# A layer norm shared out over ACT and Pool instead of DVE, in a pipelined two-layer kernel

## Chip, cores and metric

One core of a Trainium2 chip. The time is device microseconds of one execution; the kernel before takes 376.11 us (median of 3 runs, 375.54 to 376.51).

## What is computed

Eight sequences of 256 tokens, width 256, go through two layers. The first is an adapter with a layer norm, then a feed-forward part with quantized activations and weights and a convolution over the tokens; the second is another adapter with a layer norm, then a router and 16 experts, four to a token. The norm that the change touches is the first adapter's:

```python
h = relu(hidden @ w1 + b1)
x = hidden + h @ w2 + b2
mean = jnp.mean(x, axis=-1, keepdims=True)
var = jnp.mean(jnp.square(x - mean), axis=-1, keepdims=True)
normed = (x - mean) * rsqrt(var + LN_EPS)
y = normed * gamma[id] + beta[id]
# then, in the feed-forward part: quantization of y for each token
scale = 127.0 / clip(max(abs(y), axis=-1), 1e-05)
q = clip(round(y * scale), -128, 127) / scale
```

## The kernel before

A sequence b is one unit of work: TB = 2 tiles of 128 tokens by D = 256, all in float32 but for the integers of the quantized products, which are bfloat16. Each engine has its own program, written out by hand as a loop over i in which every stage stands for a sequence at some distance: i for the first adapter, i-1 and i-2 for the convolution and its SiLU, i-2 and i-3 for the second product of the feed-forward part, i-3 to i-5 for the second adapter, its norm and the router. `run(stage, b, part)` calls a stage where 0 <= b < 8. Engines follow each other by semaphores alone, and each engine's queue is in order, so these written orders set all of the timing. After the loop (from about 215 us) 79 expert tiles follow, then the sums.

The first adapter of sequence b, with its lines:

- PE `adapter0_hidden` (L573): p_a <- w1b, xTb. It waits for `s_deq`, that is for ACT to have read the last use of the bank p_a by sequence b-1. ACT `adapter0_relu` (L916) writes hT. PE `adapter0_out` (L583) adds the input and the second product in p_a.
- DVE `adapter0_stats` (L1127): bn_stats from p_a, then mean and variance in mv_a. POOL `rstd` (L490 to L493): adds epsilon and raises to -0.5.
- DVE `adapter0_norm` (L1133 to L1141): four SCALAR_TENSOR_TENSOR of 128x256 (L1114: subtract the mean, times gamma, from p_a; L1118: times rstd, plus beta), the maximum (L1140) and three small operations for the scales.
- ACT `adapter0_round` (L922) to za, PE `adapter0_quant` (L592, transposes in p_a), ACT `adapter0_integers` (L930) to qT, PE `token_scales` (L602), ACT `token_scales` (L937) to deq_bc.

The feed-forward part works on four pairs p of channel blocks: PE `up_pair(b, p)` (L610) to the bank p_pair, two banks in turn; DVE `dequant_pair` (L1143) to gb; for p = 0, 1, 2 ACT `conv_centre` (L884) and DVE `conv_sides` (L1159, four SCALAR_TENSOR_TENSOR at L1166 and L1171 whose tensors all lie in SBUF) make the convolution in cb; for p = 3 PE `conv_pair` (L624) makes it in p_pair, twelve matmuls. ACT `silu` (L897) follows; for p = 3 it reads p_pair, and `up_pair` of the next pass, p = 1, waits for it (`s_silu`, L616). DVE `hidden_scales` (L1175), ACT `hidden_round` and `hidden_integers`, PE `quant_by_channel` and `ffn_out` and DVE `hidden_residual` (L1183) finish the layer. The second adapter is PE `adapter1_in`, ACT `adapter1_x`, PE `adapter1_hidden`, ACT `adapter1_relu`, PE `adapter1_out`, with POOL `residual_and_bias` (L495 to L502, two 128x256 TENSOR_TENSOR to x1b) and DVE `adapter1_stats` and `adapter1_norm`. ACT copies xfT for the router (`normed_by_width`) and four copies of each normed row (`normed_rows`). DVE `keep_logits` (L1202) keeps the router's products.

The orders around the change are the loops at L518 (POOL), L753 (PE), L1029 (ACT) and L1428 (DVE). Pass i of PE holds adapter0_quant(i-1), so it lies beside pass i-1 of the others. SP loads weights of sequence b when `s_ya` and `s_q1` have reached b-1 (L345, L346).

## Time and profile before

| | |
|---|---|
| median of 3 runs | 376.11 us |
| profiled execution | 375.78 us |
| its span, first to last instruction | 374.0 us |
| busy: PE, DVE, ACT, POOL | 320.1, 275.2, 203.0, 180.1 us |
| mean granted clock of PE | 0.903 |

Busy time is given in us of the span; a matmul's end is modelled, so PE's is an upper value. A timeline row has the start, the time until the last of its instructions ended, the engine, the line, the operation, the tile written and those read, and their number; idle time before it and what ended that stand in brackets. Instructions of one engine overlap a little, so the cost of one in a row of many is the distance between starts.

### The profile page before, as it was taken

Reading aid. Unit: us, or ns where it says so; the run is one execution under the profiler, and the core shown is the slowest. Engines: PE = TensorE matmul, PEld = TensorE weight load, DVE = VectorE, ACT = ScalarE, POOL = GpSimd, SP = SyncE. Lnnn points to the kernel's source line nnn. Section 1 sums busy time; section 2 is a strip of 40 time slices with the busy share of each in tenths; the row PEclk is TensorE's granted clock in tenths of the full one; section 3 lists DMA queues with packets and bytes.
Section 4 is the critical chain, followed back from the end, with each engine's and each line's share of the span. In section 5 each row is a group of like instructions: output and inputs, shape, how many; then the busy total and the mean of one; then the engine's idle time right before and its main releaser. Section 6 shows DMA issues by size and latency. Waiting matters only on the chain.

```text
span 374.0 us, 7276 instructions
## 1 busy us (share of the span) xinstructions
PE 320.1 (86%) x1821; PEld 247.9 (66%) x1821; DVE 275.2 (74%) x913; ACT 203.0 (54%) x403; POOL 180.1 (48%) x224
## 2 busy tenths in 40 slices
PE   8773979999999777997584678999999999999995
PEld 3441657786868566776463466878888888888742
DVE  1279599999999999989975845784365556555696
ACT  1247586858787854899254347655543434343301
POOL 4320001131312014778487527777777777776630
PEclk9555799999999895998798659999999999999999
DMA  8614458544766202535172275797875554679796
GB/s 263 162 31 119 118 89 250 161 138 117 227 139 197 43 0 67 119 96 131 42 153 104 72 197 161 218 230 196 272 240 164 152 159 132 196 217 362 259 361 224
DMA packets 56120, 61.52 MB, mean 165 GB/s; under 512 B 10755, under 2 KB 51214, under 8 KB 56081
## 3 DMA queue, kind: packets, MB, share of 16 engines
q1 hardware_dynamic: 46400, 40.78, 41.9%
q0 software_dynamic: 6864, 16.86, 12.5%
q10 hardware_dynamic: 2816, 3.42, 2.8%
q8 instruction: 16, 0.26, 0.3%
q14 instruction: 24, 0.19, 0.2%
HBM read 39.85 MB, written 23.15 MB: 168 GB/s over the span
## 4 chain that ended last, share of the span: by engine, by line
PE 42%; DVE 42%; issue 6%; POOL 3%; DMA 3%; ACT 2%; SPq 1%; DVEq 0%; POOLq 0%; ACTq 0%
PE p_tok L796 18%; PE p_tok L818 9%; DVE cb L1166 5%; DVE q L1180 5%; PE p_pair L787 5%; DVE gb L1155 4%; DVE cb L1171 4%; POOL sent L513 2%; DMA w2b<-in_l_w2b 2%; DVE ya L1118 2%; DVE ya L1114 2%; DVE bn_a L1106 1%; DVE q L1140 1%; DVE bn_c L1106 1%; DVE yk L1114 1%
## 5 line engine op out<-in xcount | busy, mean ns | idle before, releaser
L796 PE MATMUL p_tok<-gate_up,x1T 128*128 x316 | 82.6, 384 | 0.1
L513 POOL DMA_INDIRECT sent<-rows,dest x64 | 64.1, 1002 | 27.7 <-issue 18.0
L1388 DVE SCALAR_TENSOR_TENSOR ya<-zk,act,p_tok 128x128 f32<-128x128 f32 x79 | 27.4, 347 | 50.5 <-ACT zk L996 50.0
L796 PEld LDWEIGHTS p_tok<-gate_up,x1T 128*128 128x128 f32 x316 | 54.7, 193 | 4.9 <-issue 0.7
L818 PE MATMUL p_tok<-down,za 128*128 x158 | 48.0, 386 | 0.0
L874 ACT ACTIVATE x1T<-p_pair 128x256 f32<-128x256 f32 x79 | 30.3, 383 | 32.5 <-PE p_pair L787 31.9
L996 ACT ACTIVATE zk<-p_tok 128x128 f32<-128x128 f32 x79 | 22.0, 278 | 35.8 <-PE p_tok L796 35.8
L546 POOL DMA_INDIRECT done<-zb,home x31 | 31.1, 1004 | 10.9 <-issue 5.2
L787 PE MATMUL p_pair<-ident,act 128*128 128x128 f32 x158 | 30.9, 279 | 3.6 <-DMA act<-sent 3.6
L787 PEld LDWEIGHTS p_pair<-ident,act 128*128 128x128 f32 x158 | 22.3, 144 | 12.2 <-issue 4.3
L818 PEld LDWEIGHTS p_tok<-down,za 128*128 128x128 f32 x158 | 23.8, 191 | 6.6 <-issue 0.8
L893 ACT ACTIVATE cb<-gb,convs 128x256 f32<-128x256 f32 x48 | 26.1, 594 | 3.6 <-DVE gb L1155 3.2
L492 POOL TENSOR_SCALAR rstd_c<-mv_c 128x2 f32<-128x2 f32 x8 | 2.6, 323 | 50.9 <-DVE mv_c L1109 50.9
L492 POOL TENSOR_SCALAR rstd_a<-mv_a 128x2 f32<-128x2 f32 x8 | 2.7, 331 | 48.5 <-DVE mv_a L1109 48.5
L1155 DVE TENSOR_TENSOR gb<-p_pair,deq_bc 128x512 f32<-128x512 f32 x32 | 21.7, 678 | 4.4 <-PE p_pair L620 4.4
L1166 DVE SCALAR_TENSOR_TENSOR cb<-gb,convs,cb 128x256 f32<-128x256 f32 x48 | 23.1, 521 | 0.0
L631 PE MATMUL p_pair<-gb,diag 128*128 128x256 f32 x96 | 22.4, 383 | 0.0
L620 PE MATMUL p_pair<-qT,ternary 128*128 128x256 bf16 x128 | 21.5, 301 | 1.0 <-ACT act L910 0.9
L1171 DVE SCALAR_TENSOR_TENSOR cb<-gb,convs,cb 128x256 f32<-128x256 f32 x48 | 22.4, 506 | 0.0
L501 POOL TENSOR_TENSOR x1b<-xs,bup 128x256 f32<-128x256 f32 x16 | 12.7, 814 | 18.7 <-DVE xs L1186 18.5
L913 ACT ACTIVATE act<-cb 128x512 f32<-128x512 f32 x24 | 15.0, 626 | 10.5 <-DVE cb L1171 10.4
L1180 DVE TENSOR_REDUCE q<-p_tok 128x1 f32<-128x1024 f32 x16 | 19.4, 1213 | 0.7 <-PE p_tok L646 0.7
(247 smaller groups left out, 735.1 us busy)
## 6 DMA issues: line engine op xcount, KB each, us to landing
act<-sent SPq DMA_DIRECT2D x79, 129.0 KB, 2.5
gate_up<-in_gate_upT SPq DMA_DIRECT2D x4, 1024.0 KB, 6.7
rows<-done SPq DMA_DIRECT2D x8, 512.0 KB, 7.2
sent<-pad SPq DMA_DIRECT2D x17, 129.0 KB
ga<-in_l_gamma SPq DMA_DIRECT2D x16, 128.0 KB, 4.7
be<-in_l_beta SPq DMA_DIRECT2D x16, 128.0 KB, 5.1
down<-in_downT SPq DMA_DIRECT2D x4, 512.0 KB, 7.8
xTb<-in_xT SPq DMA_DIRECT2D x7, 256.0 KB, 2.9
```

Source lines behind the costliest of these rows:

```text
L513: pool.indirect_dma_start(out=sent[:, :], in_=rows[:, t % RT, c, :], in_offset=None, out_offset=bass.IndirectOffsetOnAxis(ap=dest[:, t, c: ...
L546: pool.indirect_dma_start(out=done[:, :], in_=yr[n % YR], in_offset=None, out_offset=bass.IndirectOffsetOnAxis(ap=home[:, n % YR:n % YR + ...
L787: ins = pe.transpose(p_pair[n % 2][:, k * P:(k + 1) * P], xr[n % XR][:, k * P:(k + 1) * P], ident[:])
L796: ins = pe.matmul(p_tok[:, n % 2 * 512:n % 2 * 512 + 2 * HI], xTe[n % 2][:, k, :], gate_up[:, bass.ds(e, 1), k, :], start=k == 0, stop=k = ...
L818: pe.matmul(y_place(n), hTe[n % 2], down[:, bass.ds(e, 1), :], start=True, stop=True).then_inc(e_y, 1)
L874: return act.activation(o, i_, ACT.Copy)
L893: ins = act.activation(cb[m % 2][:, c, :], gb[m % 2][:, c, 1:S + 1], ACT.Identity, bias=convs[:, ch, 3:4], scale=convs[:, ch, 1:2])
L1155: dve.tensor_tensor(gb[m % 2][:, :, 1:S + 1], p_pair[m % 2][:, :].rearrange("p (c t) -> p c t", c=2), deq_bc[b % 2][:].rearrange("p (a t) ...
L1166: marks.append(mark(dve.scalar_tensor_tensor(cb[m % 2][:, c, :], gb[m % 2][:, c, 0:S], convs[:, ch, 0:1], cb[m % 2][:, c, :], ALU.mult, AL ...
L1171: ins = dve.scalar_tensor_tensor(cb[m % 2][:, c, :], gb[m % 2][:, c, 2:S + 2], convs[:, ch, 2:3], cb[m % 2][:, c, :], ALU.mult, ALU.add)
L1180: link(dve.tensor_reduce(q[:, 0, :], p_tok[:, j * F:(j + 1) * F], AX_X, ALU.max, apply_absolute_value=True))
L1388: dve.scalar_tensor_tensor(he[n % 2], sg[n % 2], xr[n % XR][:, D + 1:D + 2], p_tok[:, n % 2 * 512 + HI:n % 2 * 512 + 2 * HI], ALU.mult, AL ...
```

## The change

For sequences 2 to 7 the norm is computed as (x * rstd - mean * rstd) * gamma + beta. POOL computes -mean * rstd (shift_a), ACT centres and scales from p_a to ya, POOL multiplies by gamma and adds beta, 128x256 at a time, and DVE keeps the statistics, the maximum and the scales, in a stage of their own. Sequences 0 and 1 keep DVE's norm. The written orders of PE, ACT and DVE change as shown.

```diff
--- before.py
+++ after.py
@@ -58,6 +58,7 @@
     TILES = (TOP_K * TOK + E * (P - 1)) // P
     LATE = TILES - EARLY
     BATCH = 8
+    OWN_NORM = 2
     XR, YR, BACK = 14, 24, 8
     assert EARLY % BATCH == 0 and EARLY <= YR
 
@@ -114,6 +115,7 @@
         bn_a = sb("bn_a", [P, TB, 6])
         mv_a = sb("mv_a", [P, TB, 2])
         rstd_a = sb("rstd_a", [P, TB])
+        shift_a = sb("shift_a", [P, TB])
         q1 = sb("q1", [P, 4, TB])
         za = sb("za", [P, TB, D])
         qT = [sb(f"qT{n}", [P, DK, S], BF16) for n in range(2)]
@@ -216,6 +218,7 @@
         PE_SUMS = (NB - 3, NB - 2, NB - 1)
 
 
+        s_centred = sem("s_centred"); s_affine = sem("s_affine")
         s_const = sem("s_const"); s_ones = sem("s_ones"); s_ident = sem("s_ident"); s_iota = sem("s_iota")
         s_w1 = sem("s_w1"); s_w2 = sem("s_w2"); s_small = sem("s_small"); s_conv_w = sem("s_conv_w"); s_ew = sem("s_ew")
         s_x = [sem(f"s_in{n}") for n in range(2)]
@@ -443,8 +446,8 @@
         def _(pool):
             chain = [0]
 
-            def link(ins):
-                chain[0] += 1
+            def link(ins, steps=1):
+                chain[0] += steps
                 ins.then_inc(s_pool, 1)
                 pool.wait_ge(s_pool, chain[0])
 
@@ -492,6 +495,30 @@
                 link(pool.tensor_scalar(out_[:], mv[:, :, 1], LN_EPS, None, ALU.add))
                 pool.tensor_tensor(out_[:], out_[:], half[:, 0:TB], op=ALU.pow).then_inc(signal, 1)
 
+            def centre_terms(b):
+                if b < OWN_NORM:
+                    rstd(b, mv_a, rstd_a, s_mva, s_rsa)
+                    return
+                pool.wait_ge(s_mva, b + 1)
+                pool.tensor_scalar(shift_a[:], mv_a[:, :, 0], -1.0, None, ALU.mult).then_inc(s_pool, 1)
+                link(pool.tensor_scalar(rstd_a[:], mv_a[:, :, 1], LN_EPS, None, ALU.add), 2)
+                link(pool.tensor_tensor(rstd_a[:], rstd_a[:], half[:, 0:TB], op=ALU.pow))
+                pool.tensor_tensor(shift_a[:], shift_a[:], rstd_a[:], op=ALU.mult).then_inc(s_rsa, 1)
+
+            def adapter0_affine(b):
+                if b < OWN_NORM:
+                    return
+                pool.wait_ge(s_n0[b % 2], N_N0 * seq(b))
+                pool.wait_ge(s_centred, b - OWN_NORM + 1)
+                for j in range(TB):
+                    ins = pool.tensor_tensor(ya[:, j, :], ya[:, j, :], ga0[b % 2][:], op=ALU.mult)
+                    ins.then_inc(s_pool, 1)
+                chain[0] += TB
+                pool.wait_ge(s_pool, chain[0])
+                for j in range(TB):
+                    ins = pool.tensor_tensor(ya[:, j, :], ya[:, j, :], be0[b % 2][:], op=ALU.add)
+                ins.then_inc(s_affine, 1)
+
             def residual_and_bias(b):
                 pool.wait_ge(s_x1, TB * (b + 1))
                 pool.wait_ge(s_p1[b % 2], N_P1 * seq(b))
@@ -524,7 +551,8 @@
                 run(rstd, i - 4, mv_c, rstd_c, s_mvc, s_rsc)
                 run_group(send, i - 6, 2)
                 run_group(send, i - 7, 5)
-                run(rstd, i, mv_a, rstd_a, s_mva, s_rsa)
+                run(centre_terms, i)
+                run(adapter0_affine, i)
             send(1, 0)
             residual_and_bias(NB - 2)
             send(1, 1)
@@ -763,15 +791,15 @@
                 run(logits, i - 5)
                 run(hidden_by_token, i - 3, 0)
                 run(up_pair, i - 2, 2)
+                run(hidden_by_token, i - 3, 1)
+                run(adapter1_in, i - 4)
                 run(adapter0_quant, i - 1)
-                run(hidden_by_token, i - 3, 1)
-                run(token_scales, i - 1)
-                run(adapter1_in, i - 4)
                 run(up_pair, i - 2, 3)
-                run(adapter0_hidden, i)
                 run(adapter1_hidden, i - 4)
                 run(quant_by_channel, i - 3, 0)
+                run(token_scales, i - 1)
                 run(adapter1_out, i - 4)
+                run(adapter0_hidden, i)
                 run(up_pair, i - 1, 0)
             tile_expert = {}
 
@@ -918,6 +946,16 @@
                 if b:
                     act.wait_ge(s_ya, b)
                 act.activation(hT[0:A0, :], p_ad(b)[0:A0, 0:S], ACT.Relu, bias=b1b[b % 2][:, 0:1]).then_inc(s_hr, 1)
+
+            def adapter0_centre(b):
+                if b < OWN_NORM:
+                    return
+                act.wait_ge(s_rsa, b + 1)
+                act.wait_ge(s_za, TB * b)
+                for j in range(TB):
+                    ins = act.activation(ya[:, j, :], p_ad(b)[:, j * D:(j + 1) * D], ACT.Identity,
+                                         bias=shift_a[:, j:j + 1], scale=rstd_a[:, j:j + 1])
+                ins.then_inc(s_centred, 1)
 
             def adapter0_round(b):
                 act.wait_ge(s_q1, b + 1)
@@ -1038,18 +1076,19 @@
                     weight_integers(1, w2f, ternary2)
                 run(hidden_integers, i - 3, 1)
                 run(silu, i - 2, 2)
+                run(adapter0_centre, i)
                 run(silu, i - 2, 3)
                 run(normed_by_width, i - 4)
                 run(conv_centre, i - 1, 0)
-                run(adapter0_round, i)
                 run(conv_centre, i - 1, 1)
-                run(adapter0_integers, i)
                 run_group(scores, i - 4)
                 run(silu, i - 1, 0)
-                run(token_scales, i)
                 run(adapter1_x, i - 3)
+                run(adapter0_round, i)
                 run(hidden_round, i - 2, 0)
                 run(adapter1_relu, i - 3)
+                run(adapter0_integers, i)
+                run(token_scales, i)
             normed_rows(NB - 2, 0)
             normed_rows(NB - 2, 1)
             x_copy(0)
@@ -1135,8 +1174,13 @@
                 dve.wait_ge(s_n0[b % 2], N_N0 * seq(b))
                 if b:
                     dve.wait_ge(s_za, TB * b)
+                link(norm(p_ad(b), ya, ya, mv_a, rstd_a, ga0[b % 2], be0[b % 2]))
+
+            def adapter0_scales(b):
+                if b >= OWN_NORM:
+                    dve.wait_ge(s_affine, b - OWN_NORM + 1)
+                if b:
                     dve.wait_ge(s_rbT, b)
-                link(norm(p_ad(b), ya, ya, mv_a, rstd_a, ga0[b % 2], be0[b % 2]))
                 link(dve.tensor_reduce(q1[:, 0, :], ya[:], AX_X, ALU.max, apply_absolute_value=True))
                 scales(q1, wmean[:, 0:1], s_q1)
 
@@ -1415,11 +1459,13 @@
             adapter0_stats(0)
             weight_clip(0, w1f)
             adapter0_norm(0)
+            adapter0_scales(0)
             adapter0_stats(1)
             weight_sum(1, w2f)
             weight_mean(1)
             dequant_pair(0, 0)
             adapter0_norm(1)
+            adapter0_scales(1)
             dequant_pair(0, 1)
             conv_sides(0, 0)
             conv_sides(0, 1)
@@ -1444,11 +1490,11 @@
                 run(dequant_pair, i - 1, 0)
                 if i - 5 < ROUTE[EARLY_GROUPS - 1][1]:
                     run_group(destinations, i - 5)
-                run(adapter0_norm, i)
                 run(hidden_residual, i - 3, 1)
                 run(dequant_pair, i - 1, 1)
                 run(conv_sides, i - 1, 0)
                 run(keep_logits, i - 4)
+                run(adapter0_scales, i)
                 run(hidden_scales, i - 2, 0)
                 run(dequant_pair, i - 1, 2)
                 run(conv_sides, i - 1, 1)
```

## Rows read from the trace of the kernel before

**Rows 1.** Windows, us: busy PE, PEld, DVE, ACT, POOL; PEclk, DMA share, GB/s.

```profile
79.50:97.80 18.30, 17.18 (x123) 14.02 (x121) 17.92 (x48) 14.82 (x26) 3.68 (x6) 1.00 0.48 131
```

**Rows 2.** Timeline of DVE: start, us, line, operation, tiles; sequences 2, 4 and 5.

```profile
44.04 0.76 DVE L1106 BATCH_NORM_STATS2 bn_a<-p_a 128x6 f32<-128x256 f32 x2
...
51.35 1.22 DVE L1180 TENSOR_REDUCE q<-p_tok 128x1 f32<-128x1024 f32 x1
...
79.40 0.86 DVE L1114 SCALAR_TENSOR_TENSOR ya<-p_a,mv_a,ga 128x256 f32<-128x256 f32 x2
...
81.22 0.69 DVE L1140 TENSOR_REDUCE q<-ya 128x2 f32<-128x512 f32 x1
...
82.36 0.47 DVE L1186 SCALAR_TENSOR_TENSOR xs<-p_tok,q,xs 128x256 f32<-128x256 f32 x1
...
83.33 1.45 DVE L1166 SCALAR_TENSOR_TENSOR cb<-gb,convs,cb 128x256 f32<-128x256 f32 x2
...
85.50 0.18 DVE L1204 COPY lg<-p_c 128x32 f32<-128x32 f32 x1
85.60 1.21 DVE L1180 TENSOR_REDUCE q<-p_tok 128x1 f32<-128x1024 f32 x1
...
87.82 0.87 DVE L1166 SCALAR_TENSOR_TENSOR cb<-gb,convs,cb 128x256 f32<-128x256 f32 x2
...
89.40 1.22 DVE L1180 TENSOR_REDUCE q<-p_tok 128x1 f32<-128x1024 f32 x1
...
94.14 0.75 DVE L1106 BATCH_NORM_STATS2 bn_a<-p_a 128x6 f32<-128x256 f32 x2
...
97.76 0.47 DVE L1114 SCALAR_TENSOR_TENSOR ya<-p_a,mv_a,ga 128x256 f32<-128x256 f32 x1
```

**Rows 3.** Timeline of POOL in the same stretch.

```profile
82.90 1.60 POOL L501 TENSOR_TENSOR x1b<-xs,bup 128x256 f32<-128x256 f32 x2 [4.99 <-DVE xs L1186]
...
95.26 0.22 POOL L492 TENSOR_SCALAR rstd_a<-mv_a 128x2 f32<-128x2 f32 x1 [1.27 <-DVE mv_a L1109]
95.57 0.70 POOL L493 TENSOR_TENSOR rstd_a<-rstd_a,half 128x2 f32<-128x2 f32 x1
```

**Rows 4.** One line, L501: duration in ns, min/median/max.

```profile
L501 POOL TENSOR_TENSOR x1b<-xs,bup x16: 714/732/987, 64.6 to 206.8; 128x256 f32<-128x256 f32 x16
```

**Rows 5.** Timeline of ACT, sequence 4 to 5; idle before in brackets.

```profile
79.24 0.84 ACT L910 ACTIVATE act<-p_pair,convs 128x256 f32<-128x256 f32 x2 [1.10 <-PE p_pair L631]
...
80.45 1.09 ACT L893 ACTIVATE cb<-gb,convs 128x256 f32<-128x256 f32 x2
...
84.45 0.57 ACT L934 ACTIVATE qT<-p_a 128x512 bf16<-128x512 int16 x1
...
87.35 1.11 ACT L949 ACTIVATE zb<-p_tok,q 128x1024 f32<-128x1024 f32 x1 [0.27 <-DVE q L1125]
88.99 0.47 ACT L966 ACTIVATE zk<-p_c,bdn 128x256 f32<-128x256 f32 x1 [0.53 <-PE p_c L681]
...
90.35 0.46 ACT L920 ACTIVATE hT<-p_a,b1b 64x256 f32<-64x256 f32 x1
...
95.96 0.62 ACT L913 ACTIVATE act<-cb 128x512 f32<-128x512 f32 x1
```

**Rows 6.** Timeline of PE in the same stretch.

```profile
85.08 0.43 PE L607 MATMUL p_a<-ident,q 128*128 128x128 f32 x2 [0.37 <-ACT qT L934]
...
86.81 1.08 PE L579 MATMUL p_a<-xTb,w1b 128*64 128x256 f32 x4
...
89.52 0.70 PE L689 MATMUL p_c<-x1b,ident 128*128 128x256 f32 x2
...
91.35 0.60 PE L620 MATMUL p_pair<-qT,ternary 128*128 128x256 bf16 x4
```

**Rows 7.** Windows around a fall of the granted clock; columns as in rows 1.

```profile
123.60:127.10 3.50, 1.41 (x6) 0.87 (x7) 3.46 (x9) 3.42 (x5) 0.00 (x0) 1.00 0.39 63
127.10:130.50 3.40, 3.40 (x16) 2.67 (x15) 3.12 (x15) 2.14 (x5) 0.00 (x0) 0.50 0.00 0
```

## The prediction

> **What bounds the kernel now.** I read the stretch of the busy table first. While a first-adapter norm is in the pipeline, DVE is busy 17.92 of 18.30 us, PE 17.18, ACT 14.82 and POOL 3.68 [rows 1]. DVE's timeline then gives the period: the norm of sequence 4 starts at 79.40 and that of 5 at 97.76, so a full pass takes 18.36 us, and no row between them shows idle time [rows 2]. DVE sets this pace, and the change takes work from it. So the question is not whether DVE gets less to do (it does), but what it waits for afterwards, since every queue here is strictly in order.
>
> I call a pass "i" where adapter0_stats(i) is in it, and count from the start of that stats (94.14 for i=5). Before, DVE goes: stats, residual, norm of adapter 1 and one dequant in 3.62 (94.14 to 97.76), adapter 0's norm 1.82 (79.40 to 81.22), its maximum and scales 1.14 (81.22 to 82.36), residual and dequant 0.97 (to 83.33). conv_sides(i-1,0) so starts at 7.55. From its end at 85.50 to the next stats at 94.14 are 8.64 [rows 2].
>
> **The change, part by part.**
>
> *Taken from DVE*: four SCALAR_TENSOR_TENSOR, 1.82 us a sequence, six sequences: 10.9 us if nothing else moved.
>
> *Added to POOL, small ops*: the shift's multiply, and the multiply by rstd. POOL today issues a 128x2 op and the next 0.31 later; the pow takes 0.70 [rows 3]. No row shows a 128x2 multiply of two tensors on POOL: between 0.22 and 0.70; I take 0.25, as the extra in 0.70 looks like the pow. With the 0.2 of the shift, rstd and shift are ready 2.75 after the stats began, against 2.13 (94.14 to 96.27).
>
> *Added to ACT*: adapter0_centre, two 128x256 ACTIVATE from PSUM with bias and scale from SBUF. Bounds: 0.84 for two (the pair that reads PSUM with one operand from SBUF) and 1.09 (cb, with both) [rows 5]. I take 1.0, nearer to the form with both. In the old places ACT had 1.10 idle just there, waiting for PE's convolution [rows 5], so taken alone this would be free.
>
> *Added to POOL, large ops*: four 128x256 TENSOR_TENSOR a sequence at 0.73 [rows 4], with one wait between: 3.0 us, which start when the centring ends. POOL has the room. But its two x1b ops (82.90 to 84.50) stretch the DVE ops beside them: cb takes 1.45 for two, where it takes 0.87 elsewhere, and the whole of conv_sides 2.17 instead of 1.58 (87.82 to 89.40) [rows 2, 3]. So 0.59 for two POOL ops, the first of which hardly met them: about 0.48 for each POOL op that falls between DVE ops with both inputs in SBUF. The Trainium skill, "SBUF — State Buffer", section "Who interferes with whom", says that such a DVE op and a POOL op that reads SBUF lock each other out for the whole instruction. The stretched rows agree in kind, but show 0.48 and less, not the 0.73 of a whole POOL op; what the whole length would do is a rival below.
>
> *Moved*: on DVE the scales go behind conv_sides(i-1,0) and keep_logits. On ACT conv_centre(i-1,1) goes ahead of adapter0_round, and adapter0_integers and token_scales go to the end, behind hidden_round(i-2,0) and adapter1_relu. On PE both transposes of adapter 0 go later, and adapter0_hidden(i+1) goes from before adapter1_hidden to behind adapter1_out. SP's queue moves nowhere, but its wait on q1 before a load for sequence i+2 is met later; that load is needed a pass later, so I give it nothing. The bound if this cover went is one exposed load of some 3 us.
>
> *What is late next.* In the gap that the norm leaves, DVE finds residual(i-3,1), which waits for PE's second ffn_out, then up_pair(i-1,1), which can't write its bank before silu(i-2,3) has read it. That silu now stands behind the centring. Then conv_sides(i-1,0) needs conv_centre(i-1,0). The chain from stats: 2.75 for rstd, 1.0 centring, silu and xfT copy 1.21 (79.24 to 80.45), conv_centre 1.09 [rows 5], with gaps 6.2 at the least. So DVE, which could start conv_sides at 4.6 (3.62 and 0.97), starts at 6.2 or later.
>
> The affine ops run from the end of centring to 3.0 after it; conv_sides starts 2.35 after it. So the fourth op meets it (0.35), and x1b's two, next in POOL's queue, as well (0.48 each): 1.3 in all, 0.7 more than now.
>
> *The loop between two relus.* In the new orders one chain closes on itself, for a pass with every stage:
> - ACT from relu(i) to silu(i-2,2): 90.35 to 95.96, 5.61; that silu 0.52; centring 1.0; silu and xfT copy 1.21; conv_centre 1.09: 9.43 [rows 5]
> - DVE: conv_sides 1.58 and 1.3 of collision, keep_logits 0.10, scales 1.14, hidden_scales until ACT can start on it 1.75 (85.60 to 87.35): 5.87 [rows 2, 5]
> - ACT: hidden_round 1.0, adapter1_relu 0.37, integers 0.57: 1.94 (1.11, 0.47 and 0.57 less overlap) [rows 5]
> - PE: token_scales 0.25 (0.43 less overlap), adapter1_out 1.83 (89.52 to 91.35), adapter0_hidden 1.05 [rows 6], with semaphore gaps over the whole loop 0.25: 3.4.
>
> That is 20.6 against 18.36: **+2.2** for pass 5. Before, relu(i+1) didn't hang on integers or adapter1_out, which is why this loop didn't bind.
>
> The other passes, from the same durations:
> - *Pass 2*: stats 44.04, hidden_scales 51.35 [rows 2], 7.31 apart. New: rstd 2.75, centring 1.0, silu 0.73, conv_centre 1.09 with gaps 5.9, conv_sides 1.58 and 0.7 (no x1b yet), scales 1.14: 9.3. **+2.0**, all through DVE's own queue.
> - *Pass 3*: adapter 1's norm isn't there yet, so conv_sides started about 1.7 earlier than 7.55; the new chain, without the xfT copy, gives about the same start. Collision 0.7 more and scales 1.14: 1.7, a little less than the sum. And the next stats is late: from hidden_scales to stats the new chain takes 1.75, 1.94, 3.4 and 2.4 (relu and adapter0_out), 9.5 against DVE's own 8.64, so 0.85. **+2.5**.
> - *Pass 4*: conv_sides starts at 6.25 against 7.55, so 1.3 less; collision 0.7, scales 1.14, late stats 0.85. **+1.4**.
> - *Pass 6*: relu(7) is covered by the routing of group 0 on DVE, so only DVE's path counts: conv_centre is ready 9.43 after relu, stats start 2.4 after it, conv_sides at 7.05; 1.58, 1.3, keep_logits and scales 1.24, then 8.54 (85.60 to 94.14): 19.8. **+1.4**.
> - *Pass 7*: the destinations of group 0 fill DVE while rstd and centring run; the norm is saved: **-1.8**, less 0.1 for the fuller collision: -1.7.
>
> Sum 7.8. From pass 8 on the kernel is as before, and DVE and PE carry the delay on to the experts.
>
> *Clock.* At 123.6 PE stood idle for 2.1 us of a stretch with 1.41 busy of 3.50, and the next 3.4 us ran at a granted clock of 0.50, that is 1.2 GHz, with PE busy throughout [rows 7]. The new passes leave PE waits of 1.5 to 3 us (for silu(i-2,3), and for za at the transposes), longer than before. A fall costs up to 1.7 (half of 3.4) where PE is on the loop. I count one that counts: +1.5; bounds 0 and four times 1.7.
>
> The sum is against the profiled execution: 375.8 (its span is 374.0), + 7.8 + 1.5 = 385.1. The median of the runs is 0.3 above it: 385.4.
>
> **The rivals.**
> - *DVE stays the bound: faster.* For it: all engines but DVE and PE had room, ACT's idle 1.10 is just where the centring stands, and x1b might meet other DVE ops than now. It decides at conv_sides(i-1,0): if conv_centre(i-1,0) is ready within 4.6 us of stats, DVE never waits. Then each of six passes saves 1.82 less up to 0.9 of collision, 5.5 to 10.9: 365 to 371, say 369. Against it: rstd alone takes 2.75, and centring, silu, copy and conv_centre 3.3. 0.12.
> - *No new collision.* POOL's ops fall beside DVE ops with one input in PSUM, or DVE's take precedence. The loops stay: passes 3 to 6 lose 1.3 less each, pass 2 0.7: 375.8 + 7.8 - 5.9 = 378, faintly slower. 0.12. A little faster than that (shorter centring, 0.84) gives 377 and no change: 0.06.
> - *The clock decides.* PE falls to half clock in most of passes 2 to 6: 7.8 and 5 times 1.6: 391.5. 0.12.
> - *Each POOL op stops DVE for its whole 0.73.* The fourth affine op then costs 0.58 and x1b's two 1.46, 2.0 a pass instead of 1.3, in passes 3 to 6 and a little in 2: 3.0 on top, 388.4. For it: the second cb of the 1.45 pair alone took most of the stretch. Against it: the first took little. 0.08. (This is the page's rule named above.)
> - The forecast itself: 0.50, own range 380 to 388.
>
> About 0.3% (1.1 us) is what a measurement of this kernel can tell from no change. Faster 0.12, same 0.06, slower 0.82. The range reaches down to "no change" and up to the clock's case: 376.5 to 392.
>
> **What would show it.** Right: DVE idle of 1 to 3.5 us a pass before L1155 or L1166 (its lines in the changed kernel), released by ACT's cb or PE's p_pair; cb ops of 0.9 next to POOL's ya ops; stats of adapter 0 some 20 us apart for sequences 5 to 6; relu waiting for PE's adapter0_hidden, and that queued behind adapter1_out. Wrong: DVE with no idle and stats 17 us apart (the first rival), conv_sides at 1.6 throughout (the second), or a granted clock of 0.50 in several stretches between 45 and 125 (the third). If the scales wait for POOL's affine, I have its ops too short.

## The result

The changed kernel takes 389.62 us (median of 4, 388.70 to 389.98) against 375.87 of the kernel before on the same chip: a ratio of 1.0362, 95% interval 1.0337 to 1.0388. It is slower by 13.75 us. The profiled execution has a span of 387.7 us against 374.0, 13.7 more. Forecast were 385.4 and a range of 376.5 to 392; the narrower range of 380 to 388 that the forecast gave itself was missed.

The starts of adapter 0's stats, read from DVE's timeline, cut the kernel into passes. Pass i runs from stats(i) to stats(i+1), pass 7 from stats(7) to the second adapter's next stats:

| pass | 2 | 3 | 4 | 5 | 6 | 7 | sum |
|---|---|---|---|---|---|---|---|
| before, us | 14.92 | 16.82 | 18.36 | 18.34 | 26.99 | 18.10 | |
| after, us | 19.87 | 19.90 | 20.18 | 20.74 | 28.20 | 17.36 | |
| measured change | +4.95 | +3.08 | +1.82 | +2.40 | +1.21 | -0.74 | +12.7 |
| forecast, without the clock | +2.0 | +2.5 | +1.4 | +2.2 | +1.4 | -1.7 | +7.8 |

These passes hold 12.7 of the 13.7 us. Pass 2 begins 0.16 earlier than before (43.88 against 44.04), so the rest, 1.1 us, lies behind pass 7.

**Pass 5 after.** DVE's timeline, against [rows 2]:

```profile
103.83 0.76 DVE L1145 BATCH_NORM_STATS2 bn_a<-p_a 128x6 f32<-128x256 f32 x2 [0.96 <-PE p_a L616]
...
105.67 0.88 DVE L1153 SCALAR_TENSOR_TENSOR yk<-p_c,mv_c,ga 128x256 f32<-128x256 f32 x2 [0.43 <-ACT rows L902]
...
109.11 0.48 DVE L1230 SCALAR_TENSOR_TENSOR xs<-p_tok,q,xs 128x256 f32<-128x256 f32 x1 [1.04 <-PE p_tok L689]
109.81 0.69 DVE L1199 TENSOR_TENSOR gb<-p_pair,deq_bc 128x512 f32<-128x512 f32 x1 [0.22 <-PE p_pair L648]
110.61 1.35 DVE L1210 SCALAR_TENSOR_TENSOR cb<-gb,convs,cb 128x256 f32<-128x256 f32 x2
111.89 1.82 DVE L1215 SCALAR_TENSOR_TENSOR cb<-gb,convs,cb 128x256 f32<-128x256 f32 x2
...
124.57 0.76 DVE L1145 BATCH_NORM_STATS2 bn_a<-p_a 128x6 f32<-128x256 f32 x2 [0.96 <-PE p_a L616]
```

Where the rows of before had no idle time, four brackets stand now: 0.96 ahead of stats (PE's adapter0_out), 0.43 ahead of the second adapter's norm (ACT's row copies, which follow relu), 1.04 for ffn_out and 0.22 for up_pair. conv_sides starts 6.78 after stats (7.55 before) and lasts 3.10, from 110.61 to its end at 113.71. Before it is 2.24 by the same measure, and 1.66 with no POOL operation beside it (2.17 and 1.58 to the start of the next operation in [rows 2]). The four operations of the norm are gone, 1.82 us, but the waits alone add up to 2.65. What ends last ahead of conv_sides is ACT's conv_centre: it is done 0.03 before conv_sides starts, 9.3 us after relu, where 9.43 had been added up.

POOL's timeline in the same pass:

```profile
106.36 0.20 POOL L506 TENSOR_TENSOR shift_a<-shift_a,rstd_a 128x2 f32<-128x2 f32 x1
108.53 1.41 POOL L514 TENSOR_TENSOR ya<-ya,ga 128x256 f32<-128x256 f32 x2 [1.97 <-ACT ya L956]
110.02 1.66 POOL L519 TENSOR_TENSOR ya<-ya,be 128x256 f32<-128x256 f32 x2
111.64 1.78 POOL L528 TENSOR_TENSOR x1b<-xs,bup 128x256 f32<-128x256 f32 x2
```

ACT's timeline there:

```profile
101.27 0.47 ACT L948 ACTIVATE hT<-p_a,b1b 64x256 f32<-64x256 f32 x1 [1.38 <-PE p_a L607]
...
107.38 1.01 ACT L956 ACTIVATE ya<-p_a,shift_a,rstd_a 128x256 f32<-128x256 f32 x2
108.28 0.84 ACT L938 ACTIVATE act<-p_pair,convs 128x256 f32<-128x256 f32 x2
...
116.59 1.11 ACT L987 ACTIVATE zb<-p_tok,q 128x1024 f32<-128x1024 f32 x1 [0.59 <-DVE q L1164]
...
122.01 0.47 ACT L948 ACTIVATE hT<-p_a,b1b 64x256 f32<-64x256 f32 x1 [1.38 <-PE p_a L607]
```

The last small POOL operation (106.36), the multiply of two 128x2 tensors, takes 0.20 (taken: 0.25), so rstd and shift are ready 2.73 after stats (2.75). Two centrings take 1.01 and leave ACT 0.90 later (1.0). ACT was busy until then, so rstd was no wait. POOL's affine runs from 108.53, its last operation and both of x1b against conv_sides: the second half of POOL's work takes 1.66 and 1.78 for two, where 1.41 is undisturbed. From relu to relu are 20.74 us (101.27 to 122.01). The loop had been added up to 20.6.

The chain of waits of the changed kernel goes round that loop (start, us, what):

```profile
103.64 1.53 ACT rows L902 x2
...
107.48 0.77 ACT ya L956 x2
...
109.47 1.12 ACT cb L921 x2
...
110.61 1.35 DVE cb L1210 x2
...
113.95 0.64 PE p_c L701 x4
...
115.11 0.90 ACT za L965 x2
...
116.89 0.88 PE p_c L709 x4
...
120.97 1.02 PE p_a L607 x4
```

ACT in its own order from relu over the row copies and the centring (ya) to conv_centre (cb), DVE's conv_sides, then PE's adapter1_in (L701), ACT's round, PE's adapter1_hidden (L709), integers, adapter1_out, adapter0_hidden (L607) and relu again. Between conv_sides and the integers I had put scales, hidden_scales and hidden_round. The chain goes by keep_logits, adapter1_in, the x1T copy, round and adapter1_hidden instead. Both arrive almost together: hidden_round ends at 117.70, adapter1_hidden at 117.77. In the whole kernel DVE's part of the chain that ended last fell from 42% to 18%.

**Pass 2 after.** Windows, columns as in rows 1:

```profile
43.90:49.80 5.90, 3.88 (x25) 3.19 (x24) 2.30 (x7) 2.73 (x6) 3.27 (x7) 1.00 0.30 85
49.80:53.20 3.40, 2.69 (x14) 2.11 (x11) 3.33 (x9) 1.78 (x4) 1.10 (x2) 0.50 0.42 75
53.20:56.70 3.50, 1.59 (x18) 1.18 (x18) 3.43 (x9) 2.45 (x4) 0.00 (x0) 0.99 0.17 54
56.70:63.50 6.80, 6.23 (x18) 3.88 (x17) 3.94 (x10) 4.26 (x7) 0.00 (x0) 0.50 0.74 206
```

and DVE's timeline there:

```profile
49.10 0.69 DVE L1199 TENSOR_TENSOR gb<-p_pair,deq_bc 128x512 f32<-128x512 f32 x1 [3.56 <-PE p_pair L648]
...
63.75 0.76 DVE L1145 BATCH_NORM_STATS2 bn_a<-p_a 128x6 f32<-128x256 f32 x2 [3.04 <-PE p_a L616]
```

PE is busy 3.88 of 5.90 us, then runs at a granted clock of 0.50 (1.2 GHz) for 3.4; it is busy 1.59 of 3.50, and 0.50 is granted for 6.8 more. adapter0_hidden(3) and adapter0_out(3) lie in that last stretch, and DVE waits 3.04 for them. But an idle stretch of that kind did not always bring the clock down. In pass 3 of the same kernel PE is as idle, and 1.00 is granted there and behind it:

```profile
73.00:76.50 3.50, 1.37 (x12) 1.22 (x12) 3.36 (x11) 2.72 (x5) 0.00 (x0) 1.00 0.00 0
```

**Pass 7** before and after, DVE's timeline: the destinations' product, and conv_sides where x1b met it.

```profile
143.54 0.56 DVE L1314 TENSOR_TENSOR picked<-onehot,pos 128x384 f32<-128x384 f32 x1
149.70 1.82 DVE L1171 SCALAR_TENSOR_TENSOR cb<-gb,convs,cb 128x256 f32<-128x256 f32 x2
```

```profile
156.83 1.04 DVE L1358 TENSOR_TENSOR picked<-onehot,pos 128x384 f32<-128x384 f32 x1
165.06 1.66 DVE L1210 SCALAR_TENSOR_TENSOR cb<-gb,convs,cb 128x256 f32<-128x256 f32 x2
166.64 1.34 DVE L1215 SCALAR_TENSOR_TENSOR cb<-gb,convs,cb 128x256 f32<-128x256 f32 x2
```

x1b met conv_sides(6,0) before, which took 2.61 from its start to its end, and meets conv_sides(6,1) after, which takes 2.92: 0.31 more. The product of the destinations has both inputs in SBUF and now lies beside POOL's first affine operations: 0.48 more. Residual and dequant_pair take 1.26 from start to conv_sides instead of 0.97, with 0.16 of wait for up_pair: 0.29 more. With the norm's 1.82 gone that makes -0.74.

### The profile page after: what moved, and what is told of

Read it like the earlier page. It is cut to its first block, busy times and chain, and to the rows that moved or that the text cites. A ratio compares the mean times of both kernels' runs of the same rounds, so it can differ in the third digit from the quotient of the medians.

```text
span 387.7 us, 7306 instructions
## 1 busy us (share of the span) xinstructions
PE 323.9 (84%) x1821; PEld 248.2 (64%) x1821; DVE 270.8 (70%) x889; ACT 208.6 (54%) x415; POOL 201.1 (52%) x260
## 4 chain that ended last, share of the span: by engine, by line
PE 54%; DVE 18%; ACT 9%; issue 7%; POOL 7%; DMA 3%; SPq 1%; ACTq 0%; DVEq 0%; POOLq 0%
PE p_tok L824 18%; PE p_tok L846 9%; PE p_pair L815 5%; POOL sent L540 4%; PE p_tok L884 3%; DVE cb L1210 3%; DVE q L1224 2%; PE p_a L607 2%; PE p_pair L648 2%; DVE cb L1215 2%; PE p_a L615 2%; DMA w2b<-in_l_w2b 2%; PE p_a L616 1%; PE p_pair L659 1%; ACT cb L921 1%
## 5 line engine op out<-in xcount | busy, mean ns | idle before, releaser
L1210 DVE SCALAR_TENSOR_TENSOR cb<-gb,convs,cb 128x256 f32<-128x256 f32 x48 | 25.0, 561 | 0.2
L648 PE MATMUL p_pair<-qT,ternary 128*128 128x256 bf16 x128 | 22.4, 310 | 2.3 <-ACT act L938 2.0
L1215 DVE SCALAR_TENSOR_TENSOR cb<-gb,convs,cb 128x256 f32<-128x256 f32 x48 | 24.2, 545 | 0.0
L503 POOL TENSOR_SCALAR shift_a<-mv_a 128x2 f32<-128x2 f32 x6 | 1.4, 232 | 42.6 <-DVE mv_a L1148 42.6
L987 ACT ACTIVATE zb<-p_tok,q 128x1024 f32<-128x1024 f32 x16 | 17.7, 1108 | 2.9 <-DVE q L1164 2.9
```

Source lines behind the costliest of these rows:

```text
L648: ins = pe.matmul(p_pair[m % 2][:, c * S:(c + 1) * S], ternary1[:, k, ch:ch + P], qT[b % 2][:, k, :], start=k == 0, stop=k == DK - 1)
L1210: marks.append(mark(dve.scalar_tensor_tensor(cb[m % 2][:, c, :], gb[m % 2][:, c, 0:S], convs[:, ch, 0:1], cb[m % 2][:, c, :], ALU.mult, AL ...
L1215: ins = dve.scalar_tensor_tensor(cb[m % 2][:, c, :], gb[m % 2][:, c, 2:S + 2], convs[:, ch, 2:3], cb[m % 2][:, c, :], ALU.mult, ALU.add)
```

## The experiments

Each ran beside the kernel before on the same chip, three chips in all, on which the kernel before had medians of 374.55, 375.95 and 376.02. So the totals of different kernels compare by their ratios to it. The table holds their passes as above; an asterisk marks a pass from 2 to 5 with a stretch at half clock in it.

| kernel | us | 2 | 3 | 4 | 5 | 6 | 7 |
|---|---|---|---|---|---|---|---|
| before | 375.9 | 14.92 | 16.82 | 18.36 | 18.34 | 26.99 | 18.10 |
| after | 389.6 | 19.87* | 19.90 | 20.18 | 20.74 | 28.20 | 17.36 |
| orders only | 386.1 | 15.55 | 19.02 | 19.56 | 21.20* | 27.50 | 18.33 |
| old orders | 386.3 | 17.78 | 20.74* | 19.81 | 21.11* | 28.45 | 18.01 |
| small affine | 385.5 | 16.97* | 20.01* | 19.40 | 19.60 | 27.02 | 18.33 |
| small centring | 387.4 | 19.14* | 19.48 | 19.80 | 20.32 | 27.77 | 17.09 |
| centring late | 393.7 | 18.81* | 22.85* | 21.18 | 21.19 | 28.62 | 19.60 |
| after, x1b held | 385.8 | 19.38* | 19.50 | 19.60 | 20.18 | 27.76 | 17.26 |
| loop open | 393.5 | 19.82* | 23.35* | 20.99 | 20.99 | 27.41 | 17.08 |
| both open | 389.2 | 16.97* | 19.60* | 18.99 | 19.59 | 28.26 | 17.25 |
| PE kept busy | 389.1 | 17.21 | 20.98* | 21.64* | 20.74 | 28.18 | 17.21 |
| sequence 7 only | 376.0 | 14.92 | 16.81 | 18.36 | 18.35 | 26.99 | 17.57 |
| before, x1b held | 372.8 | 14.92 | 16.35 | 17.81 | 17.79 | 26.45 | 17.16 |
| both of these | 373.6 | 14.92 | 16.36 | 17.79 | 17.80 | 26.43 | 17.26 |

### The two halves of the change

**The new orders alone**, the norm on DVE in its old place:

```diff
-    OWN_NORM = 2
+    OWN_NORM = 8
...
                 if i - 5 < ROUTE[EARLY_GROUPS - 1][1]:
                     run_group(destinations, i - 5)
+                run(adapter0_norm, i)
                 run(hidden_residual, i - 3, 1)
```

> The norm is back on DVE in its old place; the new orders of PE and ACT and the later place of the scales stay. Theory (the new orders close a loop from relu to relu): without the 1.0 of centring and with the old collision the loop takes about 18.9 us against DVE's own 18.36, and in passes 3 and 4 the next stats comes 0.85 late, so stats of adapter 0 some 18.9 to 19.2 apart and in all 378 to 380. Rival (the orders cost nothing, all of it is work moved to ACT and POOL): 376, with stats 18.36 apart.

386.05 us, ratio 1.0291 (1.0233 to 1.0349). The rival falls: the orders cost by themselves. The total is 6 us above the expected 378 to 380. Passes 3 and 4 are near their forecast (19.02, 19.56 against 18.9 to 19.2); they are 2.20 and 1.20 longer than before, of the 3.08 and 1.82 of the whole change. DVE's timeline shows the 0.96 of late stats (0.85 said) and a wait that I had not seen:

```profile
98.29 0.88 DVE L1153 SCALAR_TENSOR_TENSOR yk<-p_c,mv_c,ga 128x256 f32<-128x256 f32 x2 [0.43 <-ACT rows L902]
...
117.64 0.76 DVE L1145 BATCH_NORM_STATS2 bn_a<-p_a 128x6 f32<-128x256 f32 x2 [0.97 <-PE p_a L616]
```

the second adapter's norm waits 0.43 for ACT's row copies, since xf may be overwritten only then, and they follow relu. Pass 5 has a half-clock stretch in it, and there stats of the second adapter waits 1.17 too.

**The work alone**, all orders old, the scales where the norm stood:

```diff
                 if i - 5 < ROUTE[EARLY_GROUPS - 1][1]:
                     run_group(destinations, i - 5)
+                run(adapter0_scales, i)
                 run(hidden_residual, i - 3, 1)
...
-                run(adapter0_scales, i)
                 run(hidden_scales, i - 2, 0)
```

with the lists of PE and ACT as before, but for the centring ahead of silu(i-2,3).

> The norm is shared out over ACT and POOL for sequences 2 to 7, but PE, ACT and DVE keep the orders of before; the scales stand where the norm stood, so DVE waits there for POOL's affine. Theory (the chain rstd 2.75, centring 1.0, affine 3.0 is longer than the cover that DVE has there, 3.6): DVE waits 3.2 to 3.4 and saves 1.8, so 1.4 to 1.6 more a pass in passes 2 to 6 and little in 7, no late relu: 382 to 384. Rival (the work on ACT and POOL is free and only the new orders cost): 365 to 371.

386.29 us, ratio 1.0289 (1.0184 to 1.0394), 2 above the expected. The wait is there with its size, in DVE's timeline:

```profile
107.75 0.69 DVE L1184 TENSOR_REDUCE q<-ya 128x2 f32<-128x512 f32 x1 [3.19 <-POOL ya L519]
```

DVE waits 3.19 for POOL's last add, and the undisturbed pass 4 takes 19.81, 1.45 more than before. Passes 3 and 5 hold half-clock stretches. So the rival, that only the orders cost, falls as well. By the ratios each half costs some 11 us, and the two together 13.7: they are not two terms of a sum. With the old orders DVE stands still for the affine, with the new ones behind the loop.

### The terms of the loop

**The affine made small** (its result leaves out gain and shift but for two columns):

```diff
-                    ins = pool.tensor_tensor(ya[:, j, :], ya[:, j, :], ga0[b % 2][:], op=ALU.mult)
+                    ins = pool.tensor_tensor(ya[:, j, 0:2], ya[:, j, 0:2], ga0[b % 2][:, 0:2], op=ALU.mult)
...
-                    ins = pool.tensor_tensor(ya[:, j, :], ya[:, j, :], be0[b % 2][:], op=ALU.add)
+                    ins = pool.tensor_tensor(ya[:, j, 0:2], ya[:, j, 0:2], be0[b % 2][:, 0:2], op=ALU.add)
```

> POOL's four affine operations work on 2 columns instead of 256, so the gain and shift of the norm are left out but for those; every wait stays. Theory (a POOL operation delays a DVE operation with two SBUF inputs by about 0.48): conv_sides goes from 3.0 back to 2.2 or less, 0.8 a pass in passes 3 to 6 and 0.6 in pass 2, in all 385 to 386.5. Rival (whole-length lock of 0.73 each): 0.7 more a pass, 383. Rival (collision is hidden by other waits): 389.6.

385.45 us, ratio 1.0282 (1.0223 to 1.0342) where the changed kernel has 1.0362: in the expected place, but with luck in it, as 2.90 of what the passes gained lie in pass 2, which ran at half clock for 3.5 us or so instead of 10.2. The undisturbed pass 5 is the evidence: it takes 1.14 less, and conv_sides 1.95 instead of 3.10, so all of the stretch that went reached the pass. Not all of it was the affine's: x1b, next in POOL's queue, runs earlier too, and only its second operation still meets conv_sides. DVE's timeline:

```profile
106.79 1.15 DVE L1210 SCALAR_TENSOR_TENSOR cb<-gb,convs,cb 128x256 f32<-128x256 f32 x2
107.87 0.87 DVE L1215 SCALAR_TENSOR_TENSOR cb<-gb,convs,cb 128x256 f32<-128x256 f32 x2
```

**x1b held back** in the changed kernel, so that of POOL's operations only the affine can meet conv_sides:

```diff
             def residual_and_bias(b):
                 pool.wait_ge(s_x1, TB * (b + 1))
                 pool.wait_ge(s_p1[b % 2], N_P1 * seq(b))
+                if b + 2 < NB:
+                    pool.wait_ge(s_tap, side_pairs(NP * (b + 2)))
```

> The changed kernel with the same hold on x1b. Theory (of the 1.4 of collision in conv_sides about 0.9 are x1b's two operations, and conv_sides lies in the loop from relu to relu): conv_sides 2.1 to 2.3 instead of 3.1, passes 3 to 6 0.8 to 0.9 less each, in all 385.5 to 386.5. Rival (x1b comes late for adapter1_out then, and the loop waits there): 389 to 391.

385.75 us, ratio 1.0305 (1.0232 to 1.0378). Passes 4 and 5 take 0.58 and 0.56 less, not 0.8 to 0.9, though conv_sides went from 3.10 to 2.14 in pass 5. x1b now lies beside the scales that follow, and they take 1.64 instead of 1.12, one small operation of them 0.65 instead of 0.23:

```profile
110.95 0.65 DVE L1165 TENSOR_SCALAR q<-q,wmean 128x2 f32<-128x2 f32 x1
```

So about half of the gain was lost to a second collision. PE waits longer for za with it, 1.86 instead of 1.48, and the chain of waits goes through the scales, hidden_scales and hidden_round here. The total is in the expected place, helped by where the clock fell.

**The centring made small** (the result leaves out the centred values but for two columns of each tile):

```diff
-                    ins = act.activation(ya[:, j, :], p_ad(b)[:, j * D:(j + 1) * D], ACT.Identity,
+                    ins = act.activation(ya[:, j, 0:2], p_ad(b)[:, j * D:j * D + 2], ACT.Identity,
```

> ACT centres 2 columns of each tile instead of 256; so the centring is left out but for those, every wait stays. Theory (centring is in the loop from relu to relu with its full 0.9): 0.5 to 0.6 less a pass in passes 2 to 5 and in 6, in all 386.5 to 387.5. Rival (it stands in ACT's idle time ahead of silu(i-2,3)): 389.6.

387.37 us, in the expected place. Passes 3 to 6 take 0.38 to 0.43 less each, not 0.5 to 0.6. An operation on two columns still takes time: silu follows 0.47 after the first centring instead of 0.90, so the 0.43 that was taken out is what each pass gained. ACT's idle 1.10 of [rows 5] was no cover: in the new passes ACT gets to the centring without having waited.

**silu(i-2,3) ahead of the centring:**

```diff
-                run(adapter0_centre, i)
                 run(silu, i - 2, 3)
+                run(adapter0_centre, i)
                 run(normed_by_width, i - 4)
```

> ACT does silu(i-2,3) ahead of the centring. Theory (conv_centre decides when DVE goes on, and it needs both in either order; the affine now runs 0.7 later, wholly against conv_sides): 0 to 0.6 more a pass, 390 to 392. Rival (DVE's wait for up_pair(i-1,1), which waits for silu(i-2,3), decides): 0.7 less a pass, 386.

393.71 us, ratio 1.0476 (1.0388 to 1.0563). The rival falls: up_pair's wait for the silu isn't what decides, as DVE then waits for conv_centre instead (its timeline):

```profile
88.61 0.48 DVE L1230 SCALAR_TENSOR_TENSOR xs<-p_tok,q,xs 128x256 f32<-128x256 f32 x1 [1.57 <-PE p_tok L689]
...
90.55 1.36 DVE L1210 SCALAR_TENSOR_TENSOR cb<-gb,convs,cb 128x256 f32<-128x256 f32 x2 [0.81 <-ACT cb L921]
```

Pass 5 is 0.45 longer, as expected. Pass 4 is 1.0 longer and pass 3, with the clock down in it, 3, and the total is above the expected 390 to 392: the size is missed.

### Opening the loop

**One place opened.** ACT makes the integers and token scales before hidden_round and adapter1_relu, PE does token_scales ahead of quant_by_channel and adapter0_hidden ahead of adapter1_out:

```diff
 # PE
-                run(quant_by_channel, i - 3, 0)
                 run(token_scales, i - 1)
-                run(adapter1_out, i - 4)
+                run(quant_by_channel, i - 3, 0)
                 run(adapter0_hidden, i)
+                run(adapter1_out, i - 4)
 # ACT
-                run(hidden_round, i - 2, 0)
-                run(adapter1_relu, i - 3)
                 run(adapter0_integers, i)
                 run(token_scales, i)
+                run(hidden_round, i - 2, 0)
+                run(adapter1_relu, i - 3)
```

> ACT makes the integers and token scales of sequence i ahead of hidden_round and adapter1_relu; PE makes token_scales ahead of quant_by_channel and adapter0_hidden(i+1) ahead of adapter1_out. Theory (the relu loop sets passes 2 to 5): relu comes about 3 us earlier, DVE no longer waits for PE's adapter0_out before stats, about 0.9 less a pass in passes 3 to 5 and more in pass 2, in all 385 to 387; what is left is DVE's wait for up_pair and conv_centre. Rival (the wait ahead of conv_sides sets everything, relu is hidden): 389.6.

393.52 us, ratio 1.0435 (1.0335 to 1.0536): slower still, and both expectations miss. adapter0_out is no longer waited for, as expected, but a second loop closes behind it, as DVE's timeline shows:

```profile
105.12 0.76 DVE L1145 BATCH_NORM_STATS2 bn_c<-p_c 128x6 f32<-128x256 f32 x2 [2.10 <-PE p_c L718]
...
107.65 0.76 DVE L1145 BATCH_NORM_STATS2 bn_a<-p_a 128x6 f32<-128x256 f32 x2
```

DVE's stats of the second adapter waits 2.10 for adapter1_out, which now stands behind hidden_round, quant_by_channel and adapter0_hidden.

**Both opened.** On PE adapter1_hidden goes directly behind adapter1_in, and adapter1_out and adapter0_hidden ahead of quant_by_channel; on ACT adapter1_relu, integers and token_scales ahead of hidden_round:

```diff
 # PE, behind hidden_by_token(i-3, 1)
                 run(adapter1_in, i - 4)
+                run(adapter1_hidden, i - 4)
                 run(adapter0_quant, i - 1)
                 run(up_pair, i - 2, 3)
-                run(adapter1_hidden, i - 4)
-                run(quant_by_channel, i - 3, 0)
                 run(token_scales, i - 1)
                 run(adapter1_out, i - 4)
                 run(adapter0_hidden, i)
+                run(quant_by_channel, i - 3, 0)
 # ACT, behind adapter0_round(i)
-                run(hidden_round, i - 2, 0)
                 run(adapter1_relu, i - 3)
                 run(adapter0_integers, i)
                 run(token_scales, i)
+                run(hidden_round, i - 2, 0)
```

> In the changed kernel adapter1_hidden goes ahead of adapter 0's transposes on PE, adapter1_out ahead of token_scales' successor adapter0_hidden and both ahead of quant_by_channel; on ACT adapter1_relu, integers and token_scales go ahead of hidden_round. Theory (two loops had to open at once, relu to relu and adapter1_out to the second adapter's stats): DVE waits neither for adapter0_out nor for adapter1_out, only ahead of conv_sides, passes 4 and 5 19.0 to 19.5 instead of 20.2 and 20.7, in all 385 to 387. Rival (hidden_round, now 1.5 later, delays quant_by_channel and the ffn, and a third loop closes there): 390 or more.

389.17 us, ratio 1.037 (1.0315 to 1.0426). Passes 4 and 5 take 18.99 and 19.59, 1.2 less than in the changed kernel. In them DVE waits for neither of the two. What its timeline still has of idle time in pass 5:

```profile
101.19 0.88 DVE L1153 SCALAR_TENSOR_TENSOR yk<-p_c,mv_c,ga 128x256 f32<-128x256 f32 x2 [0.47 <-ACT rows L902]
...
104.61 0.48 DVE L1230 SCALAR_TENSOR_TENSOR xs<-p_tok,q,xs 128x256 f32<-128x256 f32 x1 [1.02 <-PE p_tok L689]
105.36 0.69 DVE L1199 TENSOR_TENSOR gb<-p_pair,deq_bc 128x512 f32<-128x512 f32 x1 [0.26 <-PE p_pair L648]
```

So the theory of the loop holds for the passes. The total is above the expected 385 to 387: the profiled execution took 387.3, and of the last three distances between stats of the second adapter, where nothing of the change is left, two are 24.27 and 17.63 instead of 22.83 and 15.47. In the first of them the granted clock was 0.50 from 178.1 to 181.5, where the changed kernel had it at 1.00 throughout. Why it fell there stays open.

### The clock

**Dummy matmuls in pass 2** (the diff's keep_clock), into a bank that holds nothing then:

```diff
                 run(ffn_out, i - 4, 1)
+                if i == 3:
+                    pe.wait_ge(s_deq, 2)
+                    keep_clock(p_c[:, :], 8)
                 run(up_pair, i - 2, 1)
...
+                if i == 3:
+                    keep_clock(p_c[:, :], 10)
                 run(adapter0_quant, i - 1)
```

> Dummy bf16 matmuls of 512 columns, 8 ahead of up_pair(1,1) and 10 ahead of adapter0_quant(2), into a bank that nobody uses then, fill PE's two idle stretches of pass 2 (2.0 and 1.6 us). Theory (pass 2 took 4.95 more instead of 2.0 because PE ran at 1.2 GHz in 49.8 to 53.2 and 56.7 to 63.5): granted clock 1.00 there, pass 2 shorter by 2.5 to 2.9, in all 386.7 to 387.2. Rival (the fall does not depend on PE's idle time in pass 2): 389.6 or, as the dummies take time, more.

The windows of this kernel, columns as in rows 1:

```profile
44.00:49.80 5.80, 5.50 (x31) 3.84 (x31) 2.17 (x6) 2.73 (x6) 3.12 (x7) 1.00 0.26 53
49.80:53.20 3.40, 3.40 (x25) 2.27 (x23) 3.33 (x10) 1.73 (x3) 1.27 (x2) 1.00 0.42 114
53.20:56.70 3.50, 1.79 (x19) 1.09 (x18) 3.43 (x11) 2.51 (x4) 0.00 (x0) 1.00 0.57 92
...
73.40:76.90 3.50, 3.30 (x16) 2.46 (x15) 3.43 (x8) 2.02 (x4) 0.00 (x0) 0.51 0.56 157
```

Pass 2 is 2.66 shorter, at a full granted clock, as expected. It is then 17.21, 2.3 more than before: without the clock my +2.0 was nearly right. But the total is 389.08, not the expected 386.7 to 387.2. The clock fell at 73.4 and at 93.9 instead, in passes 3 and 4, which took 1.08 and 1.46 more. So the experiment prices the falls of pass 2, and it doesn't show what brings one about: from 53.2 to 56.7 PE was still busy for 1.79 of 3.50 us only, and no fall came behind it, where one came in the changed kernel behind 1.59.

### Sequence 7 alone, and x1b in the kernel before

**Only sequence 7** has its norm on ACT and POOL, with all orders of before:

```diff
-    OWN_NORM = 2
+    OWN_NORM = 7
...
                 run(dequant_pair, i - 1, 1)
+                if i >= OWN_NORM:
+                    run(adapter0_scales, i)
                 run(conv_sides, i - 1, 0)
```

> All orders of before; only sequence 7 has its norm on ACT and POOL, with its scales behind dequant_pair(6,1). Theory (in pass 7 the destinations of group 0 cover rstd, centring and half of the affine): 1.0 to 1.8 less than the kernel before, ratio 0.995 to 0.998. Rival (POOL's sends of group 0 start later by the 3 us of the affine, and that reaches the end): no gain or up to 2 us more.

376.03 us, ratio 1.0009 (0.9969 to 1.0048): no difference. Pass 7 is 0.53 shorter, not 1.0 to 1.8. The timelines of POOL and then of DVE in this kernel show why:

```profile
150.57 1.66 POOL L528 TENSOR_TENSOR x1b<-xs,bup 128x256 f32<-128x256 f32 x2
```

```profile
150.63 1.88 DVE L1210 SCALAR_TENSOR_TENSOR cb<-gb,convs,cb 128x256 f32<-128x256 f32 x2
```

```profile
141.97 1.03 DVE L1358 TENSOR_TENSOR picked<-onehot,pos 128x384 f32<-128x384 f32 x1
...
144.78 0.69 DVE L1199 TENSOR_TENSOR gb<-p_pair,deq_bc 128x512 f32<-128x512 f32 x1 [0.37 <-PE p_pair L648]
```

x1b runs at 150.57, behind four of the sends, and no longer against conv_sides(6,0) but against conv_sides(6,1), whose first two operations take 1.88: the collision of before is not gone, it has moved. And two costs are new. The destinations' product takes 1.03 instead of 0.56 beside POOL's affine, and up_pair is waited for, 0.37.

**x1b held back in the kernel before**, with the wait shown above:

> The kernel before, with POOL's x1b of sequence b held until conv_sides(b+2,0) is done, so that it runs beside DVE operations with one input in PSUM. Theory (collision with DVE operations of two SBUF inputs): conv_sides 1.66 instead of 2.24 in passes 3 to 6, DVE's period 17.8 instead of 18.36, 2.0 to 3.0 less in all, 373 to 374 against 376. Rival (PE, at 17.2 busy of 18.3, takes over as the bound): 1 less or nothing.

372.80 us, ratio 0.9927 (0.9891 to 0.9963): faster than both kernels. conv_sides takes 1.66 in pass 5, and passes 4 and 5 take 17.8 instead of 18.36; 3 and 6 are 0.47 and 0.54 shorter. DVE's timeline and POOL's in this kernel:

```profile
100.38 0.87 DVE L1168 SCALAR_TENSOR_TENSOR cb<-gb,convs,cb 128x256 f32<-128x256 f32 x2
101.16 0.88 DVE L1173 SCALAR_TENSOR_TENSOR cb<-gb,convs,cb 128x256 f32<-128x256 f32 x2
```

```profile
102.27 1.41 POOL L503 TENSOR_TENSOR x1b<-xs,bup 128x256 f32<-128x256 f32 x2 [7.32 <-DVE cb L1173]
```

POOL starts when the last tap (L1173) is done and needs 1.41 for two, where it needed 1.60 [rows 3]. PE didn't take over as the bound.

**The two together:**

> Old orders, only sequence 7 with its norm on ACT and POOL, and the hold on x1b. Theory: the two add, 0.5 in pass 7 and 2.0 to 3.0 from the hold: 372.5 to 374. Rival: no better than the hold alone.

373.58 us, ratio 0.9944 (0.9919 to 0.9970). The rival holds: the norm of sequence 7 adds nothing, though 373.58 lies in the expected range, and pass 7 is 17.26 with it and 17.16 without.

## Why the prediction was right, and where its sizes were off

- **The direction** came from the step "what is late next": DVE gets less to do, but waits for ACT and PE in the gap. The timeline after shows 1.04 and 0.22 of wait there in pass 5, and 3.56 in pass 2. The size was 4.2 short in the total, which is outside the forecast's own 380 to 388.
- **The loop between two relus**: 20.6 forecast, 20.74 measured. It was shown by the chain of waits, by the small centring and the small affine (what each takes out of ACT's row and of conv_sides, 0.43 and 1.15, is what pass 5 loses, 0.42 and 1.14), and by opening it, which took 1.2 from passes 4 and 5 once both places were opened. One detail was off: the chain goes through adapter1_in and adapter1_hidden, with hidden_round beside it, 0.07 ahead.
- **The new collision** was taken as 1.3 of stretch. Measured are 3.10 less 1.66, 1.44. The Trainium skill, "SBUF — State Buffer", section "Who interferes with whom", gives a lock for the length of an instruction. That the two hold each other up, the held x1b shows (2.24 to 1.66); the cost is that of my rows, 1.44 for three POOL operations, and not the 2.0 a pass that the fourth rival made of the whole length. This rival's 388.4 lies near the measured total, but its price isn't what brought the time there. What was left out are DVE's other operations beside POOL: the destinations' product in pass 7 and, where x1b was held, the scales.
- **Pass 2**, +2.0, is the step that was most undersized in the total: +4.95 was measured. 2.66 of it are the clock, the rest is right within 0.3.
- **The clock**, one fall of 1.5: the mis-sized term. It cost 2.66 in pass 2 alone. The experiment shows that it is no property of pass 2. The bounds, 0 to 6.8, held it. The sign that it was forecast by, a stretch with PE busy for 1.41 of 3.50 us, is no sure one: pass 3 after has one of 1.37 with no fall behind it.
- **Pass 3**, +2.5, and **pass 4**, +1.4, were 0.6 and 0.4 short. DVE's timelines add up to both. In pass 3 conv_sides starts where it did (6.12 after stats, 6.11 before), takes 0.89 more (0.7 said), the scales behind it take 1.12, and the way from the second adapter's stats to the next stats is 1.06 longer (0.85 said): 3.08. In pass 4 conv_sides starts 1.22 earlier (1.3 said) and takes 0.73 more, the scales take 1.12, that way is again 1.06 longer, and the rest 0.13: 1.82.
- **Pass 6**, +1.4, measured +1.21: near enough.
- **Pass 7**, -1.7, measured -0.74. The step that failed: that next to the norm's 1.82 only 0.1 of collision counts there. The fuller collision of x1b is 0.31, the destinations' product beside POOL's affine 0.48, and the late dequant_pair 0.29. The kernel with sequence 7 alone shows the last two as well.
- Of the 13.7 us, 12.7 lie in the passes; 7.8 were forecast for them, 9.3 with the clock. The 1.1 behind pass 7 was forecast as nothing, and what makes it up stays open.

Still open is how much of the total is clock: it falls at other places in every kernel, and passes of the end that hold nothing of the change differ by up to 2 us between kernels. So the totals here are good to about 2 us, and the undisturbed passes carry the argument.

## What to carry to other kernels

When an engine with no idle time is relieved, ask what it will wait for in the gap, and follow the in-order queues until the chain returns to itself: that loop, added up from single durations, gave the new period within 1%. A reordering must be priced as a change of its own; here it cost as much as the work it was made for. And before moving elementwise work to POOL, look at whether DVE's operations beside it have two inputs in SBUF: holding POOL's two x1b operations back until DVE read PSUM gained 0.7%, where sharing the norm out gained nothing or lost.

## What the runs showed of the hardware

- A POOL operation of 0.70 between DVE operations with two SBUF inputs costs DVE about 0.5: conv_sides took 3.10 instead of 1.66 with three of them. With such operations beside them, a product of 128x384 took 1.04 instead of 0.56, and even a TENSOR_SCALAR of 128x2 took 0.65 instead of 0.23. Beside DVE's TENSOR_REDUCE from PSUM, POOL's two took 1.41, and DVE's 1.22, as without them.
- Two ACT operations of 128x256 with scale and bias from SBUF take 1.01 when they read PSUM and 1.09 when they read SBUF [rows 5]; with a constant scale they take 0.84.
- The granted clock of PE fell to 0.50 behind stretches in which PE was busy 3.88 of 5.90 and 1.59 of 3.50 us, but not behind others with 1.37 and, with the dummies ahead of it, 1.79 of 3.50. With the dummies the pass ran at 1.00, and the clock fell one and two passes later.
